# Cutting the 704 inner columns of a feed-forward into chunks of 128 and 96 instead of 128 and 64

**Profile.** How to read it: one execution, slowest core, us unless ns; L and a number is a source line. 1 busy time by engine, 2 the same in 40 slices (tenths; PEclk the granted TensorE clock), 3 DMA queues, 4 the chain that set the end, 5 groups by cost and what they waited for, 6 DMA issues and landing times.

```text
span 326.4 us, 11811 instructions
## 1 busy us (share of the span) xinstructions
PE 303.4 (93%) x5142; PEld 265.7 (81%) x5142; DVE 240.5 (74%) x519; ACT 121.4 (37%) x267; POOL 26.1 (8%) x50
## 2 busy tenths in 40 slices
PE   3689999999999999999998999999999999995896
PEld 3479987997888889998886999998888777794774
DVE  4889978996747657868665335878864889999982
ACT  3654534444452332344324433334331433240421
POOL 1030210000012000100120001000010100000000
PEclk9999999999999999999997999999999999999799
DMA  7997003100010000000000000000000000000001
GB/s 244 323 329 262 1 3 100 34 4 2 2 52 19 2 4 2 2 1 2 16 21 4 2 4 2 2 4 3 5 16 18 2 4 4 5 0 0 2 0 64
DMA packets 8821, 12.80 MB, mean 39 GB/s; under 512 B 826, under 2 KB 5698, under 8 KB 8772
## 3 DMA queue, kind: packets, MB, share of 16 engines
q1 hardware_dynamic: 8772, 12.06, 11.2%
HBM read 11.01 MB, written 1.05 MB: 37 GB/s over the span
## 4 chain that ended last, share of the span: by engine, by line
PE 81%; DVE 10%; DMA 3%; issue 3%; ACT 1%; SPq 1%; POOL 0%; DVEq 0%; ACTq 0%
PE psum L1226 71%; PE psum L1416 2%; DMA ffw_raw<-in_L_ffn_aux_weight_dram 2%; PE psum L1542 2%; PE psum L1438 1%; DMA tokw_raw<-in_L_tok_W_dram 1%; PE psum L1297 1%; PE psum L1322 1%; DVE qs L846 1%; DVE hha L849 1%; DVE qma L1174 1%; PE psum L1253 1%; PE psum L1345 1%; ACT qma L759 1%; PE psum L1519 1%
## 5 line engine op out<-in xcount | busy, mean ns | idle before, releaser
L555 POOL TENSOR_TENSOR ln_rs<-ln_mv,minus_half 128x1 f32<-128x1 f32 x40 | 24.9, 628 | 262.4 <-DVE ln_mv L917 262.4
L1226 PE MATMUL psum<-aT_hi,wqkv_hi 128*128 128x256 f32 x128 | 37.5, 293 | 0.4 <-DVE xT_lo L865 0.2
L1226 PE MATMUL psum<-aT_lo,wqkv_hi 128*128 128x256 f32 x128 | 36.1, 282 | 0.0
L1226 PE MATMUL psum<-aT_hi,wqkv_lo 128*128 128x256 f32 x128 | 35.9, 280 | 0.0
L570 ACT ACTIVATE qkT<-psum 128x512 f32<-128x512 f32 x32 | 18.9, 598 | 36.2 <-PE psum L1226 36.0
L1226 PE MATMUL psum<-wout_s,oT 128*128 128x256 f32 x128 | 29.4, 383 | 0.0
L1226 PEld LDWEIGHTS psum<-wout_s,oT 128*128 128x128 f32 x128 | 23.7, 190 | 3.4
L1226 PEld LDWEIGHTS psum<-aT_hi,wqkv_hi 128*128 128x128 f32 x128 | 24.1, 188 | 1.2 <-issue 0.9
L1226 PEld LDWEIGHTS psum<-aT_lo,wqkv_hi 128*128 128x128 f32 x128 | 24.1, 188 | 0.0
L1226 PEld LDWEIGHTS psum<-aT_hi,wqkv_lo 128*128 128x128 f32 x128 | 24.1, 188 | 0.0
L1226 PE MATMUL psum<-bias_parts,pick_r 128*128 128x256 f32 (+1 forms) x40 | 15.1, 378 | 6.2 <-DVE tokw_lo L865 1.6
(11 more groups left out here) (227 smaller groups left out, 754.1 us busy)
## 6 DMA issues: line engine op xcount, KB each, us to landing
x_in<-in_x_dram SPq DMA_DIRECT2D x4, 512.0 KB, 4.3
wqkv_raw<-in_L_attn_w_qkv_dram SPq DMA_DIRECT2D x4, 512.0 KB, 6.4
wout_s<-in_L_attn_w_out_dram SPq DMA_DIRECT2D x4, 256.0 KB, 3.4
out_dram<-res SPq DMA_DIRECT2D x8, 128.0 KB, 1.7
wqkv_raw<-in_L_attn_w_qkv_dram SPq DMA_DIRECT2D x1, 768.0 KB, 7.5
w_raw<-in_L_attn_W_qkv_dram SPq DMA_DIRECT2D x1, 768.0 KB, 10.2
wdn_raw<-in_L_ffn_w_down_dram SPq DMA_DIRECT2D x1, 704.0 KB, 9.0
wgu_raw<-in_L_ffn_w_gate_dram SPq DMA_DIRECT2D x1, 640.0 KB, 6.0
```

The lines of the kernel that those rows point to most:

```text
L555: nc.gpsimd.tensor_tensor(ln_rs[:, s, k, j:j + 1], ln_mv[:, s, k, j, 1:2], minus_half[:, :], ALU.pow).then_inc(rstd_ready[f"{k}_{j}"], 1)
L1226: return nc.tensor.matmul(o_, a, b, start=first, stop=last)
```

**Timings so far.**

- three runs: 325.51, 326.44, 325.51 us; median 325.51
- profiled execution, span from first to last instruction: 326.4 us
- PE busy: 303.4 us, 93%
- DVE busy: 240.5 us, 74%
- ACT busy: 121.4 us, 37%

**Computes.**

```python
def fp4_linear(x, w):
    xq = fp4_quant_dequant(x)      # blocks of 16 along the last dim
    wq = fp4_quant_dequant(w)
    return jnp.einsum('bsk,nk->bsn', xq, wq)
gate = fp4_linear(x, w_gate)       # w_gate, w_up: 704 x 256
y = fp4_linear(x, w_up)
h = jax.nn.silu(gate) * y          # tokens x 704
return fp4_linear(h, w_down)       # w_down: 256 x 704
```

**Change tried.** The 704 columns are cut into `WHOLE` = 4 chunks of 128 and two of `SIDE` = 96. The number of chunks stays six, the orders of all engines stay as they are, and the gate and up products still work on halves of 352 columns. ACT copies the last two chunks with one instruction, since both now have the same number of partitions.

```diff
-FC = -(-FF // P)
+WHOLE = FF // P - 1
+SIDE = (FF - WHOLE * P) // 2
+CHUNKS = [(c * P, P) for c in range(WHOLE)] + [(WHOLE * P + n * SIDE, SIDE) for n in range(2)]
+FC = len(CHUNKS)
...
             def fp4_rows(m, k, v):
-                whole = FF // P
-                load_w(k, wgu_raw[:, m, 0:whole, :], v[0:whole * P, :].rearrange("(c p) n -> p c n", p=P))
-                load_w(k, wgu_raw[0:FF - whole * P, m, whole, :], v[whole * P:FF, :])
+                load_w(k, wgu_raw[:, m, 0:WHOLE, :], v[0:WHOLE * P, :].rearrange("(c p) n -> p c n", p=P))
+                load_w(k, wgu_raw[0:SIDE, m, WHOLE:FC, :], v[WHOLE * P:FF, :].rearrange("(c p) n -> p c n", p=SIDE))
...
-            nc.gpsimd.memset(wgu_raw[FF % P:P, :, FC - 1, :], 0.0).then_inc(filled["raw_rows"], 1)
+            nc.gpsimd.memset(wgu_raw[SIDE:P, :, WHOLE:FC, :], 0.0).then_inc(filled["raw_rows"], 1)
...
-                        copy(wdn[:, 4, :], b[:, 0, :])
-                        copy(wdn[0:64, 5, :], b[0:64, 1, :]).then_inc(prep.emptied(0, f"wdn{g}"), 1)
+                        copy(wdn[0:SIDE, WHOLE:FC, :], b[0:SIDE, :, :]).then_inc(prep.emptied(0, f"wdn{g}"), 1)
...
-                        copy(hT[:, 4, :], b[:, 0, :])
-                        last = copy(hT[0:FF % P, 5, :], b[0:FF % P, 1, :])
+                        last = copy(hT[0:SIDE, WHOLE:FC, :], b[0:SIDE, 0:FC - WHOLE, :])
...
-                            w = min(P, FF - c * P)
-                            last = nc.tensor.transpose(b[:, (c - 4 * r) * P:(c - 4 * r) * P + w],
+                            at, w = CHUNKS[c]
+                            last = nc.tensor.transpose(b[:, at - 4 * r * P:at - 4 * r * P + w],
                                                        wgu_raw[0:w, m, c, k * P:(k + 1) * P], ident[0:w, 0:w])
...
-                        w = min(P, FF - (2 * g + k) * P)
+                        at, w = CHUNKS[2 * g + k]
                         for c in range(KC):
                             last = nc.tensor.transpose(b[0:w, k * D + c * P:k * D + (c + 1) * P],
-                                                       wdn_raw[:, c, (2 * g + k) * P:(2 * g + k) * P + w], ident)
+                                                       wdn_raw[:, c, at:at + w], ident)
...
-                        w = min(P, FF - c * P)
+                        at, w = CHUNKS[c]
                         last = nc.tensor.transpose(b[0:w, (c - 4 * m) * P:(c - 4 * m + 1) * P],
-                                                   of("hh", i, j)[:, c * P:c * P + w], ident)
+                                                   of("hh", i, j)[:, at:at + w], ident)
...
-                        w = min(P, FF - c * P)
+                        w = CHUNKS[c][1]
                         last = mm(b[:, 0:D], of("hT", i, j)[0:w, c, :], wdn[0:w, c, :], c == 0, c == FC - 1)
```

**Outcome.** Change in run time: -0.68%.

The changed kernel takes 323.97 us (median of 12 runs, 323.5 to 325.5), the kernel before 325.98 (12 runs): a ratio of 0.9932, 95% interval 0.9907 to 0.9958. That is 2.0 us less by the medians and 2.2 by the ratio. Forecast: 323.2 us, a gain of 2.3, taken from a median of 325.51 over three runs; from 325.98 the same gain makes 323.7.

The account below looks back on a forecast made before the run. PE was taken to set the pace to about 279 us, then DVE, then a tail. Savings of 0.97 + 1.13 + 0.27 = 2.37 us, less 0.1, gave 2.3: from 325.51 to 323.2 us, range 322.1 to 325.0.

Parts of the forecast that it names:

- gate and up stages: Four gate and up transpose stages, 50 to 83 us: 0.24 saved in each, 0.97 us together (bounds 0.7 and 1.0).
- `down_0.0` and `down_1.1`: Two of the four `down` stages before 279 us: 0.29 saved in each, within a sum of 1.13 us.
- What PE gives back: In PE stretches, 0.1 us taken off for places where PE waits for a DVE result that moves less.
- DVE takes it up: Rival: DVE's work from 255 us hangs on its own earlier work; gain only 0.3 to 1.5, about 324.6; chance 0.14.
- cost at nothing: Edits taken as free: `hT1` copies and transposes, `wdn` copies, the last memset, and the differently divided weight loads.
- the forecast's own: Range of the 2.3 us forecast alone, without rivals: 322.6 to 323.9 us; chance 0.56.
- The tail: After DVE's last `hh`: 0.08 of PE's 0.14 us start delay and 0.19 in `down_1.3` saved, 0.27 us together.
- the signs: If right: `down_1.3`'s last six records take 1.46 us, not 1.65; PE waits about 1 us before the last `hh`.
- That rows do not matter: Rival: matmuls of 64 and 128 rows take about the same time, so no change, 325.5 us; chance 0.04.
- A form of its own: Rival: 96 rows count as a separate form in transposes and `down`, 1.3 us slower, 326.8 us; chance 0.08.
- The clock: Rival: 1.2 GHz stretch from 175.56 to 178.98 us costs 1.6; escaped, 321.6 (chance 0.08); another such stretch, 324.8 (0.10).

Follow-up runs that it names:

- the second profile of before: Another profiled execution of the unchanged kernel before: span 324.6 us, time 326.68; the low clock nowhere while PE works.
- the two halves: Kernel before with 96-row chunks only in the gate and up weights: 325.71 us, ratio 0.9982; or only in `down`: 325.06, 0.9961.
- the padded kernel: Against the kernel before: five chunks of 128 kept, the last run with 128 rows, 64 against zeros: 324.12 us, ratio 0.9926.
- two copies: Changed kernel, but ACT copies the two chunks of `hT1` with two instructions again: 324.14 us, ratio 0.994.
- 124 and 68: Changed kernel with the last 192 columns split into 124 and 68 rows in place of 96 and 96: 323.88 us, ratio 0.9925.

**Why the prediction was right, and where its sizes were off.**

**The mechanism holds.** Products with 64 rows among those of 128 keep PE from loading ahead; those with 68, 96, 124 and padded 128 rows are free of it, and the price of a 64-row product was measured by itself. The 64-row records are late at the entry and at the way back, and the second of them is late as well, though it stands between 64 rows on both sides: at the end of `down_0.0` in the second profile of before the three steps are 0.31, 0.32 and 0.31 us, in place of 0.22. The Trainium skill, "TensorEngine Tiling (Array Packing)", section "Key Properties", has TensorE drained at a change of tiling mode. The late entry and the late way back agree with that; the late second record is no change of mode, and this sentence does not explain it. The Trainium skill's list of configurations on that page has neither 96 nor 68 rows; by these runs they are as 128.

**What belongs to the change.** One pair of executions mixes the change with waits that come and go. The steps below do not. I took them from nine profiles: the kernel before and the changed one twice each, the two halves, the padded kernel, two copies, and 124 and 68. They are alike, within 0.04 us, wherever the 64-row chunk stands at that place (for `down` in three profiles) and wherever it does not (six). Each runs from the first record of the stage to the second record behind it, for the gate and up transposes to the fifth behind.

| step, us | with 64 rows | without | saved | forecast |
|---|---|---|---|---|
| three gate and up stages, each | 1.31 | 1.02 | 0.29 | 0.24 |
| the fourth | 1.64 | 1.34 | 0.30 | 0.24 |
| `down_0.0` and `down_1.1`, each | 3.10 | 2.71 | 0.39 | 0.29 |
| `down_1.0` | 2.89 | 2.69 | 0.20 | 0.20 |
| `down_0.1` | 3.05 | 2.70 | 0.35 | 0.35 |
| from the end of `down_0.0` to `down_1.0`, and from that of `down_0.1` to `down_1.1` | 5.12, 7.59 | 5.20, 7.73 | -0.08, -0.14 | 0 |
| from the `ffc` products behind `down_1.1` to the second stage after them | 1.00 | 1.25 | -0.25 | -0.1 |
| tail, DVE's last `hh` to its last add | 5.52 | 5.24 | 0.28 | 0.27 |

Two exceptions are the second gate stage of the two kernels with half of the change (1.35 in both), and the gate stages of the padded kernel (1.07 and 1.36). The steps sum to 1.17 + 1.33 - 0.22 - 0.25 + 0.28 = 2.3 us, where the forecast had 0.97 + 1.13 - 0.1 + 0.27 = 2.3.

**That the sums agree so well is in part luck.** Three sizes were off. In the gate and up stages I took 0.11 for each of five transposes, but the one with 64 rows moves only 64 columns (its form is 64x64) and is shorter, as those of 96x96 are, which step by 0.09 in the changed kernel: the saving up to the successor is 0.24 (0.90 to 0.66), not 0.18. In `down_0.0` and `down_1.1` I read the price up to the first record behind the chunk, against steps of 0.216; up to the second record, kernel against kernel, it is 0.39. These two terms were 0.4 too small. What PE gives back was also about 0.4 too small: behind `down_1.1`, PE's load for the transposes of `n_b` now waits 0.43 us for DVE's `n_b`, in the changed kernel first, in the second profile of before below it:

```profile
247.41 0.20 PEld L1438 LDWEIGHTS psum<-cst,n_b 128*128 128x128 f32 x2 [0.43 <-DVE n_b L922]
249.65 0.34 PEld L1438 LDWEIGHTS psum<-cst,n_b 128*128 128x128 f32 x2
```

That is the rival "DVE takes it up" in small, 0.25 us. The 0.08 lies in the `hT1` transposes, which I had cost at nothing; the 0.14 lies in the transposes behind `down_0.1`, and its cause is open.

**The rest between the two executions.** The timelines have 2.62 - 2.04 = 0.58 given back behind `down_1.1`. Beyond the 0.25, about 0.10 goes at 259 us, 0.17 at 274.01, and 0.08 in DVE's stretch. The steps at the first two places vary as much among the nine profiles with either chunk (1.24 to 1.38 us and 3.27 to 3.71), so I do not count them to the change; the cause of the last is open. The wait at 274.01 is put down to ACT's `nT_a`, but that copy is over at 273.80. The measured 2.0 us (medians) and 2.2 (ratio) are as near to the steps' 2.3 as the interval (1.4 to 3.0 us) can tell. The time, 323.97, lies inside the range and 0.1 beyond the upper end of the forecast's own (322.6 to 323.9).

**The tail, and the signs.** The tail came term by term: PE starts on the last `hh` 0.05 us after DVE's end instead of 0.14, and `down_1.3` is 0.19 shorter, its last six records taking 1.46 instead of 1.65. PE stands still 0.59 us for that `hh`, where I had said about 1.

**The rivals.** That rows do not matter is out: 0.34 us between 64 and 128 rows, with the same columns and the same number of products. A matmul itself is not much longer with 64 rows (428 ns on average in `down`, 379 with 128); what differs is the start of the one behind it. The Trainium skill's sentence in "TensorE: Matmul & The Clock Gate", section "Why this matters for your kernels", is on the length alone. A form of its own is out: 96-row loads have no wait ahead of them. The clock is there, but it varies with the execution and is no effect of the change; half of 3.42 us is 1.7, not the 1.6 that I gave.

**A reading of mine that was wrong.** I took it that little lies around the span, since the span of 326.4 was about as long as the longest run. It is 2.1 us in both later executions (324.38 for 322.3, 326.68 for 324.6). By that the profiled execution of before took about 328.5 and was one of the long ones; since the sum was taken off the median, the forecast did not suffer from it.

**What to carry to other kernels.**

Look in the groups by form for weight loads that are idle beforehand with no releaser; where they have 64 rows among loads of 128, another division of the contracted length, or padding with zeros, took away 0.2 to 0.4 us here each time, with the number of PE's instructions unchanged. Count only the places where PE sets the pace, and take off more than a token for the stages behind: of 2.5 us saved up to the last `down` before DVE's stretch, 0.5 was given back. Before a difference of some microseconds between two profiles is explained, take a second profile of the same kernel: waits without a releaser, and the clock behind one of them, made 2.5 us here. What repeats is the length of a stage; compare stages over several profiles.

**What the runs showed that I had not expected.**

Sixteen records, matmuls and weight loads, put where PE had nothing to do cost 3.3 us, 64 cost 18.7 and 128 about 24, through waits elsewhere in the stream (3 and 4 in the two profiles without them, 12 on the same line with 64 records) and the low clock behind some of them. The change of this document left PE's 5142 matmuls and their order as they were. In these runs a few records more were enough to outweigh its gain of 2 us.
